# Attention and mixture-of-experts layer on one core: scores from fp32 rows in two float32r parts instead of bf16 rows in three parts

## The chip, the cores and the metric

The kernel runs on one core of a Trainium2 chip. The metric is the device time of one execution in microseconds (us); the median of three executions is given. The profile is of one further execution, taken by the hardware profiler.

## The reference, cut to what matters

`x` is 8 batches of 1024 tokens with 128 features, all in fp32. There are 16 heads of 8 features.

```python
qkv = einsum('bnc,cd->bnd', x, w_qkv)          # 128 x 384
q, k, v = split in 16 heads of 8;  q = q * 8 ** -0.5
attn = softmax(einsum('bhnd,bhmd->bhnm', q, k))
x = layernorm(x + (attn @ v) @ w_proj + b_proj)
x = layernorm(x + shared_ffn(x) + sum over the top 2 of 8 experts of gate * expert(x))
```

## The kernel before, in words

The work is four blocks, one behind the other; every engine meets the others at the end of each.

**The front** (lines 140 to 367) goes through the 8 batches. For each, ScalarE's queue loads x (L254), TensorE makes q and k transposed (features on partitions, 1024 tokens in the free dimension; L221, eight instruction records a batch) and v (L226), ScalarE copies q and k out of PSUM (L275) and v into `v_all` (L288). A bf16 product alone would be too coarse for the scores, so q and k are cut into three bf16 parts each: ScalarE casts the high part (L281), VectorE subtracts it (L302), GpSimd makes the middle part (L365), VectorE the low part (L307). SyncE stores the parts to DRAM in the order in which the score product wants them as rows (L200: 3 stores for q, 6 for k, 256 KB each), 48 rows a head and 8 more for a shift. The shift is an upper bound of each query's scores: VectorE takes the largest |k| of each feature (L316), ScalarE multiplies |q| with it (L264, tile `bound`), and SyncE stores it as 8 rows of q beside the parts (L203); k has -1 in those rows, so the score product subtracts the bound. TensorE sums the bound by head (L241, `bound_sums`, placed behind the next batch's v product and ahead of the batch after that), VectorE takes its largest value (L327), and after the last batch one number `loose` says whether any bound is above 30 (L332 to L336).

**The exact maxima** (lines 382 to 469) are computed only where `loose` is set. With these inputs it is not: each engine reads the number and goes on.

**The attention** (lines 472 to 622) goes through 16 iterations of two groups of four heads. TensorE computes transposed scores a pair of heads at a time (L552): 56 rows for each head, one head at partition 0 and one at 64, so that two products share the array. ScalarE takes the exponential of a pair, 1024 columns (L603); TensorE weighs v with the fp32 result (L567), four heads side by side in 32 columns each. A step is two pairs, four score products and four weighings; TensorE's order is written by hand: the two score pairs three ahead, then the weighing, and once in 8 steps a transpose of the finished outputs (L575). There are 512 steps. VectorE copies and normalises an output chunk once in 8 steps (L612 to L619). SyncE loads the rows of a group from DRAM two groups ahead (`load_rows`, 8 DMAs a group), and in the first iteration the nine weights of the tail and the first x tile (L508 to L513).

**The tail** (`mixed_tail`) does the projection, the norms and the experts.

The steps of the prediction touch these lines:

```python
sp.wait_ge(split, count(it, 4, 2 * u + s + 1))               # L197, ahead of the stores L200
wait(act, stored[v], ...)                                    # L263, ahead of bound L264
pe.wait_ge(bound_out, count(it, 2, u + 1))                   # L237, ahead of the sums L241
for p in (2 * s + PAIRS_IN_FLIGHT, 2 * s + PAIRS_IN_FLIGHT + 1):   # L584
    score_pair(it, p)
weigh(it, s)                                                 # L587
```

Of the kernel before, what the change touches and what calls it, by code (L numbers as in the profile page):

```python
# [6 lines left out]
BF16 = mybir.dt.bfloat16  # L7
ALU = mybir.AluOpType
# [4 lines left out]
PARTS = 6  # L13
# [9 lines left out]
def count(it, per, k):  # L23

    return it * per + k
# [9 lines left out]
def rounds(eng, n, body):  # L35

    body(0, True, n == 1)
    if n > 2:
        with eng.Fori(1, n - 1) as it:
            body(it, False, False)  # L40
    if n > 1:
        body(n - 1, False, True)

# [23 lines left out]
def seq_postln_moe_kernel(nc: bass.Bass, xT, x, w_qkv, w_proj, b_proj, router_wT, router_bias,  # L67
# [10 lines left out]
    ROWS = D * PARTS + D  # L78
    SHIFT = D * PARTS
# [10 lines left out]


    Q_PARTS = (0, 1, 2)
    K_PARTS = (2, 1, 1, 0, 0, 0)
    Q_SHIFT = D * len(Q_PARTS)
    Q_RUNS = ((0, 0, D), (D, 0, 2 * D), (3 * D, 0, Q_SHIFT))
    Q_RUNS_SHIFTED = Q_RUNS[:2] + ((3 * D, 0, Q_SHIFT + D),)
    K_RUNS = ((0, 0, SHIFT),)

    q_rows = nc.dram_tensor("q_rows", [B * HEADS, Q_SHIFT + D, N], BF16, kind="Internal").ap()
    k_rows = nc.dram_tensor("k_rows", [B * HEADS, SHIFT, N], BF16, kind="Internal").ap()  # L100

    with ExitStack() as top:
# [13 lines left out]
        q_sb = sb("q_sb", [P, 2, 2, N], BF16)  # L116
        k_sb = sb("k_sb", [P, 2, 2, N], BF16)

# [18 lines left out]
        v_zero = sem("v_zero")  # L137


        with ExitStack() as ctx:  # L140
            w_sb = sb("w_sb", [C, 3 * C], ctx=ctx)
            x_sb = sb("x_sb", [C, 2, N], ctx=ctx)
            qk = sb("qk", [C, 2, 2, N], ctx=ctx)
            rest = sb("rest", [C, 2, N], ctx=ctx)
            parts = sb("parts", [C, 2, 2, 3, N], BF16, ctx=ctx)
            minus1 = sb("minus1", [D, 2, N], BF16, ctx=ctx)
            m_ones = sem("m_ones", ctx)
            k_ones = sem("k_ones", ctx)
            STORES = len(Q_PARTS) + len(K_PARTS) + 1
# [3 lines left out]
            bound = sb("bound", [C, 2, N], BF16, ctx=ctx)  # L153
# [6 lines left out]
            bound_out = sem("bound_out", ctx)  # L160
            bound_mm = sem("bound_mm", ctx)
# [11 lines left out]
            hi_out = sem("hi_out", ctx)  # L173
            split = sem("split", ctx)
            rest_out = sem("rest_out", ctx)
            mid_out = sem("mid_out", ctx)
            stored = [sem(f"stored{i}", ctx) for i in range(2)]
# [7 lines left out]
            @block.sync  # L185
            def _(sp):
                sp.dma_start(w_sb[:], w_qkv).then_inc(w_in, 16)

                sp.wait_ge(m_ones, 1)
                for hh in range(2):  # L190
                    for u in range(2):
                        sp.dma_start(k_sb[64 * hh + SHIFT:64 * hh + ROWS, u], minus1[:]).then_inc(k_ones, 16)

                def body(it, first, last):
                    for u in range(2):
                        for s, (rows, order) in enumerate(((q_rows, Q_PARTS), (k_rows, K_PARTS))):
                            sp.wait_ge(split, count(it, 4, 2 * u + s + 1))  # L197

                            for t, part in enumerate(order):
                                sp.dma_start(rows[bass.ds((it * 2 + u) * HEADS, HEADS), t * D:(t + 1) * D, :],  # L200
                                             parts[:, u, s, part]).then_inc(stored[u], 16)
                        sp.wait_ge(bound_out, count(it, 2, u + 1))
                        sp.dma_start(q_rows[bass.ds((it * 2 + u) * HEADS, HEADS), Q_SHIFT:Q_SHIFT + D, :],  # L203
                                     bound[:, u]).then_inc(stored[u], 16)
                rounds(sp, B // 2, body)
                sp.wait_ge(k_ones, 64)
                for u in range(2):
                    sp.wait_ge(stored[u], B // 2 * STORES * 16)

            @block.tensor  # L210
            def _(pe):
# [23 lines left out]
                def bound_sums(it, u):  # L235

                    pe.wait_ge(bound_out, count(it, 2, u + 1))  # L237
# [7 lines left out]
                rounds(pe, B // 2, body)  # L245
# [4 lines left out]
            def _(act):  # L250
# [7 lines left out]
                def bounds(it, u):  # L258
# [27 lines left out]

# [6 lines left out]
                rounds(act, B // 2, body)  # L293
# [3 lines left out]
            def _(dve):  # L297
                def take_rest(it, u, s):
                    dve.wait_ge(hi_out, count(it, 4, 2 * u + s + 1))

                    wait(dve, split, count(it, 4, 2 * u + s - 1))
                    dve.tensor_tensor(rest[:, s], qk[:, u, s], parts[:, u, s, 0], ALU.subtract).then_inc(rest_out, 1)  # L302

                def take_lo(it, u, s):
                    dve.wait_ge(mid_out, count(it, 4, 2 * u + s + 1))
                    dve.wait_ge(rest_out, count(it, 4, 2 * u + s + 1))
                    dve.tensor_tensor(parts[:, u, s, 2], rest[:, s], parts[:, u, s, 1],  # L307
                                      ALU.subtract).then_inc(split, 1)
# [15 lines left out]
                def largest(it, u):  # L324

                    dve.wait_ge(bound_mm, count(it, 2, u + 1))
# [3 lines left out]
                rounds(dve, B // 2, body)  # L330
# [8 lines left out]
            def _(pool):  # L339
                pool.memset(ident[:], 1.0).then_inc(id_one, 1)  # L340
                pool.wait_ge(id_one, 1)
                pool.affine_select(out=ident[:], in_=ident[:], compare_op=ALU.is_equal, fill=0.0, base=0,
# [757 lines left out]
```

## Time and profile before

| what | us |
|---|---|
| median of three runs (lowest, highest) | 1465.99 (1465.6, 1466.1) |
| profiled execution: span from first to last instruction | 1462.4 |
| front, to the last store's issue | 0 to 99.2 |
| block change and number `loose` read | to 107.3 |
| attention, first exponential | 115.6 |
| attention, last exponential starts | 1053.5 |
| tail | 1058 to 1462.4 |

The profiled execution has no time of its own beside the three runs; its span lies 3.6 us below their median, and that much stands around the span. ScalarE is busy 1145.7 us of the span, TensorE 1323.8 us (matmuls are pipelined, and their records overlap), VectorE 510.3 us, GpSimd 135.6 us. The shares are means over stages with different limits, so they are read stage by stage.

### The profile page before, as it was taken

How to read it: one execution, taken by the hardware profiler on the slowest of the kernel's cores; microseconds unless marked ns; L12 is line 12 of the kernel's file. 1: busy time of each engine (PE TensorE's matmuls, PEld its weight loads, DVE VectorE, ACT ScalarE, POOL GpSimd, SP SyncE). 2: the span in 40 equal slices, each digit the busy share in tenths (PEclk: the TensorE clock that was granted, in tenths of full speed). 3: DMA queues.
4: the chain of work that ended last, by engine and by line, in shares of the span. 5: the costliest groups of instructions: out<-in, count | busy, mean ns of one | idle time of the engine just before them, and what ended most of it. 6: DMA issues, size and time to landing. Idle time of an engine off the chain costs nothing. (4 is left out here: it accounts for less than half of the span.)

```text
span 1462.4 us, 25743 instructions
## 1 busy us (share of the span) xinstructions
PE 1323.8 (91%) x8674; PEld 490.3 (34%) x8674; DVE 510.3 (35%) x1603; ACT 1145.7 (78%) x1337; POOL 135.6 (9%) x176
## 2 busy tenths in 40 slices
PE   6728999999999999999999999999899999999997
PEld 3412222222222222222222222222266666666665
DVE  6950101010101010101000000000169999899998
ACT  5538999999999999999999999999834434343442
POOL 5440000000000000000000000000011212121210
PEclk8869999999999999999999999999999999999999
DMA  6964100010011000100010001000000101010100
GB/s 197 289 216 102 41 25 23 25 45 23 23 26 44 23 23 23 47 23 23 23 47 23 23 23 47 23 23 24 7 9 15 30 14 29 14 29 14 29 15 22
DMA packets 49923, 63.19 MB, mean 43 GB/s; under 512 B 5952, under 2 KB 25280, under 8 KB 49888
## 3 DMA queue, kind: packets, MB, share of 16 engines
q1 hardware_dynamic: 48736, 58.55, 14.3%
q10 hardware_dynamic: 1152, 4.19, 0.8%
q8 instruction: 19, 0.31, 0.1%
q14 instruction: 16, 0.13, 0.0%
HBM read 37.43 MB, written 25.17 MB: 43 GB/s over the span
## 5 line engine op out<-in xcount | busy, mean ns | idle before, releaser
L603 ACT ACTIVATE p_sb<-psum 128x1024 f32<-128x1024 f32 x1024 | 938.9, 1342 | 23.1 <-PE psum L552 23.1
L567 PE MATMUL psum<-p_sb,v_w 128*32 128x512 f32 x4096 | 546.3, 605 | 0.4 <-ACT p_sb L603 0.4
L552 PE MATMUL psum<-q_sb,k_sb 56*128 56x512 bf16 x2048 | 371.2, 386 | 55.4 <-ACT p_sb L603 12.3
L552 PEld LDWEIGHTS psum<-q_sb,k_sb 56*128 56x128 bf16 x2048 | 92.9, 93 | 556.7 <-ACT p_sb L603 543.4
L612 DVE COPY o_sb<-psum 128x512 f32<-128x512 f32 x64 | 44.3, 692 | 652.4 <-PE psum L567 652.4
L933 ACT ACTIVATE act_h<-psum 128x512 f32<-128x512 f32 x128 | 75.1, 597 | 139.2 <-PE psum L827 139.0
L1021 DVE SCALAR_TENSOR_TENSOR acc<-psum,comb,acc 128x128 f32<-128x128 f32 x512 | 143.9, 343 | 12.8 <-DVE acc L1021 3.0
L849 PEld LDWEIGHTS psum<-e,act_h 128*128 128x128 f32 x1024 | 130.6, 191 | 42.9 <-issue 40.6
L849 PE MATMUL psum<-e,act_h 128*128 128x128 f32 x1024 | 137.6, 278 | 0.2
L827 PE MATMUL psum<-x1T,e 128*128 128x512 f32 x256 | 130.2, 599 | 0.5 <-DVE silu L1042 0.5
L567 PEld LDWEIGHTS psum<-p_sb,v_w 128*32 128x32 f32 x4096 | 80.6, 108 | 132.9 <-issue 127.1
L523 POOL COPY v_w<-v_all 128x256 f32 (+1 forms) x32 | 12.9, 402 | 892.9 <-PE psum L567 878.1
L615 DVE RECIPROCAL r_sb<-psum 128x16 f32<-128x16 f32 x64 | 16.4, 257 | 220.0 <-PE psum L575 220.0
L827 PE MATMUL psum<-x1T,s 128*128 128x512 f32 x128 | 67.8, 616 | 3.7 <-DVE silu L1042 2.9
L771 POOL TENSOR_TENSOR rstd<-ve,neg_half 128x4 f32<-128x4 f32 x32 | 32.5, 1014 | 277.9 <-DVE ve L959 277.9
L365 POOL TENSOR_TENSOR parts<-qk,parts 128x1024 bf16<-128x1024 f32 x16 | 48.8, 3061 | 37.8 <-ACT parts L281 37.8
L575 PEld LDWEIGHTS psum<-ident,o_sb 128*128 128x128 f32 x256 | 26.8, 140 | 54.5 <-issue 52.8
L933 ACT ACT_TABLE_LOAD x16 | 20.5, 1283 | 31.2 <-PE psum L827 31.1
L221 PE MATMUL psum<-x_sb,w_sb 128*128 128x512 f32 x64 | 39.1, 767 | 5.4 <-DMA x_sb<-in_xT 5.4
L827 PEld LDWEIGHTS psum<-x1T,e 128*128 128x128 f32 x256 | 39.1, 191 | 11.6 <-DVE silu L1042 10.1
L575 PE MATMUL psum<-ident,o_sb 128*128 128x128 f32 x256 | 42.0, 286 | 0.8 <-DVE o_sb L612 0.8
L923 ACT ACTIVATE sig<-psum 128x512 f32<-128x512 f32 x32 | 19.0, 594 | 20.6 <-PE psum L827 14.4
(90 smaller groups left out, 724.7 us busy)
## 6 DMA issues: line engine op xcount, KB each, us to landing
k_rows<-parts SPq DMA_DIRECT2D x48, 256.0 KB, 3.8
k_sb<-k_rows SPq DMA_DIRECT2D x64, 192.0 KB
q_sb<-q_rows SPq DMA_DIRECT2D x64, 128.0 KB
q_rows<-parts SPq DMA_DIRECT2D x24, 256.0 KB, 3.0
x_sb<-in_xT ACTq DMA_DIRECT2D x8, 512.0 KB, 5.1
q_sb<-q_rows SPq DMA_DIRECT2D x64, 64.0 KB
x_t<-in_x SPq DMA_DIRECT2D x16, 256.0 KB, 2.8
result<-o_t SPq DMA_DIRECT2D x16, 256.0 KB, 2.3
```

The lines of the kernel that those rows point to most:

```text
L221: mm = pe.matmul(qk_ps[:, s, c * NC:(c + 1) * NC], w_sb[:, s * C:(s + 1) * C], x_sb[:, u, c * NC:(c + 1) * NC], start=True, stop=True)
L365: pool.tensor_tensor(parts[:, u, s, 1], qk[:, u, s], parts[:, u, s, 0], ALU.subtract).then_inc(mid_out, 1)
L552: mm = pe.matmul(psum[:, 2 * slot(p) + hh], k_sb[rows, u, pair, t * P:(t + 1) * P], q_sb[rows, u, pair, c * NC:(c + 1) * NC], start=True, ...
L567: mm = pe.matmul(psum[32 * j:32 * j + 32, 6 + o % 2], v_w[:, u, t, j, :], p_sb[:, s % EXP_SLOTS, j, :], start=(t == 0), stop=(t == NT - 1))
L575: mm = pe.transpose(psum[:, 6 + o % 2, t * P:(t + 1) * P], o_sb[:, o % 2, t * P:(t + 1) * P], ident[:])
L603: act.activation(p_sb[:, s % EXP_SLOTS, 2 * pair:2 * pair + 2, :], psum[:, 2 * slot(p):2 * slot(p) + 2, :], ACT.Exp).then_inc(exps, 1)
L612: dve.tensor_copy(o_sb[:, o % 2], psum[:, 6 + o % 2]).then_inc(o_out, 1)
L771: pool.tensor_tensor(rstd_2[:, which], ve_2[:, which], neg_half[:], ALU.pow).then_inc(std_out[which], 1)
L827: pe.matmul(psum[:, H_BANKS[n % 3]], weights, x1T[:, u], start=True, stop=True).then_inc(up, 1)
L849: mm = pe.matmul(y[:, t], act_h[:, (n - 1) % 3, tok], e2[:, n - 1], start=True, stop=True)
L933: act.activation(act_h[:, e % 3], psum[:, H_BANKS[(2 * SB + e) % 3]], ACT.Gelu).then_inc(gelu_out, 1)
L1021: ins = dve.scalar_tensor_tensor(out=acc[:, v, t], in0=y[:, t], scalar=comb[:, t, n - 1:n], in1=acc[:, v, t], op0=ALU.mult, op1=ALU.add)
```

## The change

q and k stay in SBUF in fp32 for all batches (`qk_all`). Each is cut into two float32r parts, high and low, by two VectorE instructions, and the score is the sum of three products (high times high, low times high, high times low): 24 rows a head, with the 8 shift rows 32. The four heads of a group lie at partitions 0, 32, 64 and 96. In the front only batch 0 is cut and stored; batch b + 1 is cut by VectorE inside the attention, after the first and the second output chunk of batch b's first iteration, and stored by SyncE between its loads (six stores of 512 KB). The shift rows are stored in the front for all batches as before, now 512 KB each. The bound is written as float32r, and a new VectorE copy makes the bf16 tile `coarse` for `bound_sums`. k's rows of the first two groups are loaded within the front. A group's rows come with one DMA for q and four for k. The -1 rows are a GpSimd memset of all of `k_sb`, the zeros of `v_w` move from GpSimd to VectorE, and the loops of the front are unrolled. `attn_all` becomes a view of `v_all`. The block of the exact maxima is rewritten to read `qk_all`. The tail is as it was.

```diff
-    ROWS = D * PARTS + D
-    SHIFT = D * PARTS
+    ROWS = 32
+    SHIFT = D * PRODUCTS
...
+    HI, LO = 0, 1
+    Q_ORDER = (HI, LO, HI)
+    K_ORDER = (HI, HI, LO)
+
+    q_rows = nc.dram_tensor("q_rows", [B * HEADS, ROWS, N], F32, kind="Internal").ap()
+    k_rows = nc.dram_tensor("k_rows", [B * HEADS, SHIFT, N], F32, kind="Internal").ap()
...
+        qk_all = sb("qk_all", [P, B, 2, N])
         v_all = sb("v_all", [P, GROUPS // 2, 2, NT, GROUP * D])
-        attn_all = sb("attn_all", [P, GROUPS // 2, 2, CH, CT, GROUP * D])
+        attn_all = v_all[:].rearrange("p a b (c t) d -> p a b c t d", c=CH)
...
-        q_sb = sb("q_sb", [P, 2, 2, N], BF16)
-        k_sb = sb("k_sb", [P, 2, 2, N], BF16)
+        q_sb = sb("q_sb", [P, 2, N])
+        k_sb = sb("k_sb", [P, 2, N])
+        parts = sb("parts", [P, 2, 2, N], F32R)
...
+        def split_parts(dve, b, s, n):
+
+            dve.wait_ge(q_stored if s == 0 else k_stored, 16 * PRODUCTS * b) if n else None
+            dve.tensor_copy(parts[:, s, HI], qk_all[:, bass.ds(b, 1), s].rearrange("p o n -> p (o n)")).then_inc(hi_out, 1)
+            dve.wait_ge(hi_out, b * 2 + s + 1)
+            dve.tensor_tensor(parts[:, s, LO], qk_all[:, bass.ds(b, 1), s].rearrange("p o n -> p (o n)"),
+                              parts[:, s, HI], ALU.subtract).then_inc(lo_out, 1)
+
+
+        def store_parts(sp, b, s):
+
+            sp.wait_ge(lo_out, b * 2 + s + 1)
+            rows, order, done = ((q_rows, Q_ORDER, q_stored), (k_rows, K_ORDER, k_stored))[s]
+            for t, part in enumerate(order):
+                sp.dma_start(rows[bass.ds(b * HEADS, HEADS), t * D:(t + 1) * D, :],
+                             parts[:, s, part].bitcast(F32)).then_inc(done, 16)
+
+        def load_k(sp, g, u):
+
+            if isinstance(g, int) and g == 0:
+                sp.wait_ge(k_ones, 1)
+            for j in range(GROUP):
+                sp.dma_start(k_sb[ROWS * j:ROWS * j + SHIFT, u],
+                             k_rows[bass.ds(g * GROUP + j, 1)].rearrange("h r n -> (h r) n")).then_inc(k_in[u], 16)
 
         with ExitStack() as ctx:
             w_sb = sb("w_sb", [C, 3 * C], ctx=ctx)
             x_sb = sb("x_sb", [C, 2, N], ctx=ctx)
...
+                        sp.dma_start(q_rows[bass.ds((it * 2 + u) * HEADS, HEADS), SHIFT:ROWS, :],
+                                     bound[:, u].bitcast(F32)).then_inc(shift_stored[u], 16)
+                        if first and u == 0:
+                            store_parts(sp, 0, 0)
+                            store_parts(sp, 0, 1)
+                        if first and u == 1:
+                            sp.wait_ge(k_stored, 16 * PRODUCTS)
+                            load_k(sp, 0, 0)
+                            load_k(sp, 1, 1)
+                unrolled(B // 2, body)
                 for u in range(2):
-                    sp.wait_ge(stored[u], B // 2 * STORES * 16)
...
-                                       bound[:, u % 2, c * NC:(c + 1) * NC], start=True, stop=True)
+                                       coarse[:, u % 2, c * NC:(c + 1) * NC], start=True, stop=True)
...
-                    wait(act, stored[v], count(it + (u - v) // 2, STORES * 16, 0))
-                    act.activation(bound[:, v], qk[:, v, 0], ACT.Abs, scale=k_abs[:, v:v + 1]).then_inc(bound_out, 1)
+                    wait(act, shift_stored[v], count(it + (u - v) // 2, 16, 0))
+                    wait(act, coarse_out, count(it, 2, u - 1))
+                    act.activation(bound[:, v], qk_all[:, bass.ds(it * 2 + u, 1), 0].rearrange("p o n -> p (o n)"),
+                                   ACT.Abs, scale=k_abs[:, v:v + 1]).then_inc(bound_out, 1)
...
-                            wait(act, bound_out, count(it, 2, u - 1))
-                            wait(act, mid_out, count(it, 4, 2 * u + s - 3))
-                            act.activation(qk[:, u, s], qk_ps[:, s], ACT.Copy,
+                            act.activation(qk_all[:, bass.ds(it * 2 + u, 1), s].rearrange("p o n -> p (o n)"),
+                                           qk_ps[:, s], ACT.Copy,
                                            scale=scale if s == 0 else 1.0).then_inc(qk_out, 1)
-                            act.wait_ge(qk_out, count(it, 4, 2 * u + s + 1))
-                            if not first:
-
-                                act.wait_ge(stored[u], count(it, STORES * 16, 0))
-                            act.activation(parts[:, u, s, 0], qk[:, u, s], ACT.Copy).then_inc(hi_out, 1)
                             if s == 0 and not (first and u == 0):
                                 bounds(it, u - 1)
...
+                dve.memset(v_w[:], 0.0).then_inc(v_zero, 1)
+                dve.wait_ge(v_zero, 1)
+                dve.memset(v_w[:, :, :, :, D:D + 1], 1.0).then_inc(v_zero, 1)
...
-                        take_rest(it, u, 0)
-                        take_rest(it, u, 1)
-                        take_lo(it, u, 0)
-                        dve.tensor_reduce(k_abs[:, u:u + 1], qk[:, u, 1], AX.X, ALU.max,
-                                          apply_absolute_value=True).then_inc(k_abs_out, 1)
-                        take_lo(it, u, 1)
+                        dve.wait_ge(qk_out, count(it, 4, 2 * u + 2))
+
+                        wait(dve, bound_out, count(it, 2, u - 1))
+                        dve.tensor_reduce(k_abs[:, u:u + 1],
+                                          qk_all[:, bass.ds(it * 2 + u, 1), 1].rearrange("p o n -> p (o n)"),
+                                          AX.X, ALU.max, apply_absolute_value=True).then_inc(k_abs_out, 1)
+                        if first and u == 0:
+                            split_parts(dve, 0, 0, False)
+                            split_parts(dve, 0, 1, False)
                         if not (first and u == 0):
...
+                    v = u % 2
+                    dve.wait_ge(bound_out, count(it, 2, u + 1))
+
+                    wait(dve, bound_mm, count(it, 2, u - 1))
+                    dve.tensor_copy(coarse[:, v], bound[:, v].bitcast(F32)).then_inc(coarse_out, 1)
...
-                            pool.wait_ge(hi_out, count(it, 4, 2 * u + s + 1))
-                            pool.tensor_tensor(parts[:, u, s, 1], qk[:, u, s], parts[:, u, s, 0],
-                                               ALU.subtract).then_inc(mid_out, 1)
...
+                pool.memset(k_sb[:], -1.0).then_inc(k_ones, 1)
...
+                def load_q(g, u):
+
+                    sp.dma_start(q_sb[:, u], q_rows[bass.ds(g * GROUP, GROUP)].rearrange(
+                        "h r n -> (h r) n")).then_inc(q_in[u], 16)
+
+                def body(b, first, last):
+                    for h in range(2):
+                        it = b * 2 + h
+                        for u in range(2):
+
+                            wait(sp, scores, count(it, PAIRS, (u + 1) * PAIRS // 2 - PAIRS))
+                            if h == 0 and u == 0 and not first:
+                                sp.wait_ge(q_stored, 16 * PRODUCTS * (b + 1))
+                                sp.wait_ge(k_stored, 16 * PRODUCTS * (b + 1))
+                            load_q(2 * it + u, u)
+                            if not (first and h == 0):
+                                load_k(sp, 2 * it + u, u)
+                        if h == 0 and not last:
+                            store_parts(sp, b + 1, 0)
+                            store_parts(sp, b + 1, 1)
+                        if first and h == 0:
...
-                        pe.wait_ge(rows_in[u], count(it + nxt, LOADED, LOADED))
+                        pe.wait_ge(q_in[u], count(it + nxt, 16, 16))
+                        pe.wait_ge(k_in[u], count(it + nxt, K_LOADS, K_LOADS))
...
-                        rows = slice(64 * hh, 64 * hh + ROWS)
-                        mm = pe.matmul(psum[:, 2 * slot(p) + hh], k_sb[rows, u, pair, t * P:(t + 1) * P],
-                                       q_sb[rows, u, pair, c * NC:(c + 1) * NC], start=True, stop=True)
+                        j = 2 * pair + hh
+                        rows = slice(ROWS * j, ROWS * (j + 1))
+                        mm = pe.matmul(psum[:, 2 * slot(p) + hh], k_sb[rows, u, t * P:(t + 1) * P].bitcast(F32R),
+                                       q_sb[rows, u, c * NC:(c + 1) * NC].bitcast(F32R),
+                                       start=True, stop=True)
...
+                            if h == 0 and o < 2 and not last:
+                                split_parts(dve, b + 1, o, True)
```

## Rows read from the trace of the kernel before

**Rows 1.** The page of the profile: busy us (share of the span) and instructions by engine.

```profile
PE 1323.8 (91%) x8674; PEld 490.3 (34%) x8674; DVE 510.3 (35%) x1603; ACT 1145.7 (78%) x1337; POOL 135.6 (9%) x176
```

**Rows 2.** Stretches view, 60 to 80 us: length, then busy us (count) of each engine, clock, DMA share, GB/s.

```profile
60.00:80.00 20.00, 15.60 (x65) 8.92 (x64) 16.99 (x13) 12.30 (x19) 12.36 (x4) 0.91 0.96 308
```

**Rows 3.** Line 603 alone, the exponentials, durations in ns and idle time before them.

```profile
L603 ACT ACTIVATE p_sb<-psum x1024: 1017/1347/1447, 115.6 to 1053.5; 128x1024 f32<-128x1024 f32 x171
  PE psum L552: 23.1, 2
```

**Rows 4.** Timeline of TensorE in the attention: start us, us, what.

```profile
399.85 0.66 PE L575 MATMUL psum<-ident,o_sb 128*128 128x128 f32 x4
400.44 0.60 PE L552 MATMUL psum<-q_sb,k_sb 56*128 56x512 bf16 x4
400.97 1.07 PE L567 MATMUL psum<-p_sb,v_w 128*32 128x512 f32 x8
401.97 0.62 PE L552 MATMUL psum<-q_sb,k_sb 56*128 56x512 bf16 x4
403.52 0.91 PE L552 MATMUL psum<-q_sb,k_sb 56*128 56x512 bf16 x4
```

**Rows 5.** Groups of instructions by line, 0 to 200 us: weight loads.

```profile
L552 PEld LDWEIGHTS psum<-q_sb,k_sb 56*128 56x128 bf16 x186 | 8.3, 93 | 52.1 <-ACT p_sb L603 48.5 <-issue 2.9
L226 PEld LDWEIGHTS psum<-w_sb,x_sb 128*128 128x128 f32 x128 | 15.6, 192 | 3.8 <-issue 3.8
```

**Rows 6.** Timeline, the second batch of the front.

```profile
12.13 3.60 PE L221 MATMUL psum<-x_sb,w_sb 128*128 128x512 f32 x8
14.05 1.02 ACT L275 ACTIVATE qk<-psum 128x1024 f32<-128x1024 f32 x1
15.56 1.95 PE L226 MATMUL psum<-w_sb,x_sb 128*128 128x128 f32 x16
20.71 0.60 PE L241 MATMUL psum<-bound,head_of 128*16 128x512 bf16 x2 [3.19 <-ACT bound L264]
```

**Rows 7.** Groups of instructions by line, 0 to 200 us: VectorE and ScalarE.

```profile
L302 DVE TENSOR_TENSOR rest<-qk,parts 128x1024 f32<-128x1024 f32 x16 | 28.5, 1798 | 18.3 <-ACT parts L281 18.1
L316 DVE TENSOR_REDUCE k_abs<-qk 128x1 f32<-128x1024 f32 x8 | 9.6, 1205 | 0.0
L264 ACT ACTIVATE bound<-qk,k_abs 128x1024 bf16<-128x1024 f32 x8 | 9.1, 1138 | 8.1 <-DVE k_abs L316 8.1
L612 DVE COPY o_sb<-psum 128x512 f32<-128x512 f32 x5 | 3.5, 692 | 73.9 <-PE psum L567 73.9
```

**Rows 8.** Timeline, the end of the front and the start of the attention.

```profile
96.08 1.21 DVE L327 TENSOR_REDUCE b_max<-psum 16x1 f32<-16x1024 f32 x1 [1.20 <-PE psum L241]
97.93 0.15 DVE L336 CAST loose<-psum 1x1 int32<-1x1 f32 x1 [0.28 <-PE psum L247]
98.50 0.72 SPq L203 DMA_DIRECT2D q_rows<-bound  x1
107.35 6.21 PE L536 MATMUL psum<-v_all,ident 128*128 128x512 f32 x10 [9.46 <-PEq L382]
115.58 4.69 ACT L603 ACTIVATE p_sb<-psum 128x1024 f32<-128x1024 f32 x5 [22.75 <-PE psum L552]
120.94 0.43 SPq L513 DMA_DIRECT2D x_t<-in_x  x1
```

**Rows 9.** The tile bound, stores of its rows.

```profile
DMA to landing us min/median/max: 3.4/4.7/6.9
```

**Rows 10.** Timeline of TensorE, the bound sums of two batches, with the idle time ahead.

```profile
64.84 0.60 PE L241 MATMUL psum<-bound,head_of 128*16 128x512 bf16 x2 [2.05 <-ACT bound L264]
74.90 0.60 PE L241 MATMUL psum<-bound,head_of 128*16 128x512 bf16 x2 [2.35 <-ACT bound L264]
```

**Rows 11.** Stretches of 2 us behind them: TensorE busy us (count), clock, DMA share, GB/s.

```profile
65.00:67.00 2.00, 2.00 (x5) 0.84 1.00 303
75.00:77.00 2.00, 2.00 (x6) 1.00 0.98 298
```

More of the change, by code:

```diff
@@ L7 @@
 BF16 = mybir.dt.bfloat16
+F32R = mybir.dt.float32r
 ALU = mybir.AluOpType
@@ L42, in rounds, with unrolled @@
         body(n - 1, False, True)
+def unrolled(n, body):
+    for i in range(n):
+        body(i, i == 0, i == n - 1)
 class Chain:
@@ L172, in seq_postln_moe_kernel @@
             v_out = sem("v_out", ctx)
[L173 to L177, printed above, removed]
+            shift_stored = [sem(f"shift_stored{i}", ctx) for i in range(2)]
             id_one = sem("id_one", ctx)
@@ L187, in _ @@
                 sp.dma_start(w_sb[:], w_qkv).then_inc(w_in, 16)
[L189 to L192, printed above, removed]
                 def body(it, first, last):
                     for u in range(2):
[L196 to L201, printed above, removed]
-                        sp.wait_ge(bound_out, count(it, 2, u + 1))
[L203 to L206, printed above, removed]
+                        sp.wait_ge(bound_out, count(it, 2, u + 1))
+                        sp.dma_start(q_rows[bass.ds((it * 2 + u) * HEADS, HEADS), SHIFT:ROWS, :],
[8 more added lines that the diff above has]
+                unrolled(B // 2, body)
                 for u in range(2):
-                    sp.wait_ge(stored[u], B // 2 * STORES * 16)
+                    sp.wait_ge(shift_stored[u], B // 2 * 16)
             @block.tensor
@@ L400, in _ @@
             def _(sp):
-                def body(it, first, last):
-                    for u in range(2):
-                        wait(sp, s_mm, count(it, 2 * TILES, (u - 1) * TILES))
-                        load_rows(sp, q_rows, Q_RUNS, q_sb, u, it, qk_in[u])
-                        load_rows(sp, k_rows, K_RUNS, k_sb, u, it, qk_in[u])
+                def body(b, first, last):
+                    for g in range(GROUP):
+                        wait(sp, s_mm, count(b, GROUP * TILES, g * TILES))
+                        for s, dst in enumerate((qm, km)):
+                            for j in range(GROUP):
+                                rows = slice((g * GROUP + j) * D, (g * GROUP + j + 1) * D)
+                                sp.dma_start(dst[ROWS * j:ROWS * j + D],
+                                             qk_all[rows, bass.ds(b, 1), s].rearrange(
+                                                 "p o n -> p (o n)")).then_inc(qk_in, 16)
@@ L407, in _, with body @@
                 with sp.If(sp.value_load(loose[:], min_val=0, max_val=HEADS) > 0):
-                    rounds(sp, ITS, body)
+                    rounds(sp, B, body)
             @block.tensor
             def _(pe):
-                def body(it, first, last):
-                    for u in range(2):
-                        pe.wait_ge(qk_in[u], count(it, LOADED, LOADED))
+                def body(b, first, last):
+                    for g in range(GROUP):
+                        u = g % 2
+                        pe.wait_ge(qk_in, count(b, GROUP * LOADED, (g + 1) * LOADED))
@@ L422, in body @@
                                 mm = pe.matmul(s_ps[:, i % 2, c * NC:(c + 1) * NC],
-                                               q_sb[rows, u, pair, t * P:(t + 1) * P],
-                                               k_sb[rows, u, pair, c * NC:(c + 1) * NC], start=True, stop=True)
+                                               qm[rows, t * P:(t + 1) * P],
+                                               km[rows, c * NC:(c + 1) * NC], start=True, stop=True)
                             mm.then_inc(s_mm, 1)
-                        pe.wait_ge(s_max, count(it, 2 * TILES, (u + 1) * TILES))
@@ L437, in _, with body @@
                 chain = Chain(dve, m_step)
-                def body(it, first, last):
-                    chain.begin(it, first)
-                    for u in range(2):
+                def body(b, first, last):
+                    chain.begin(b, first)
+                    for g in range(GROUP):
+                        u = g % 2
                         for i in range(TILES):
                             j, t = divmod(i, NT)
-                            dve.wait_ge(s_mm, count(it, 2 * TILES, u * TILES + i + 1))
+                            dve.wait_ge(s_mm, count(b, GROUP * TILES, g * TILES + i + 1))
@@ L445, in body @@
                             dve.tensor_reduce(mx[:, u, t, j:j + 1], s_ps[:, i % 2], AX.X,
                                               ALU.max).then_inc(s_max, 1)
[L447 to L449 removed]
+                        dve.wait_ge(m_tr, count(b, GROUP, g + 1))
+                        wait(dve, m_store, count(b, 64, 16 * g))
                         chain.step(dve.tensor_copy(shift[:, 0], t_ps[0:GROUP]))
[L451 removed]
```

164 lines of the change are left out of this document (65 added, 99 removed).

## The prediction

> **What bounds the kernel now.** I read the page first. TensorE shows the largest share [rows 1], but its records overlap, so the share doesn't say who bounds. The stretches by time split the span in three. From the exponentials' line [rows 3] the attention is ScalarE's: 1024 instructions start between 115.6 and 1053.5 us, so one takes 937.9 / 1023 = 0.917 us and a step of two 1.834 us, and ScalarE stood idle ahead of them for 23.1 us in all, nearly the whole of it before the first one [rows 8]. No wait of the attention can be removed; only its start can move, or TensorE can become slower than 1.834 us a step. The tail is not touched. What is left is the time ahead of the first exponential, 115.6 us.
>
> In that front, 60 to 80 us stands for the middle [rows 2]: the DMA engines are 0.96 busy at 308 GB/s, VectorE 85%, ScalarE 62%. Ten stores of 256 KB and an x load of 0.5 MB are 3.1 MB a batch, which is 10 us at 308 GB/s. The bound sums of batch 0 start at 20.7 [rows 6]; those of batch 7 end as its maximum starts, at 96.1 [rows 8], so begin near 95.0, and the seven periods between are 10.6 us each. So the front is held by the stores, with VectorE close behind.
>
> **What the change removes.** Seven eighths of the part stores, 72 of 80 stores less the batch that is left: now 24.7 MB pass in the front. After: eight shift stores of 0.5 MB, six part stores of 0.5 MB, 4.2 MB of x, 0.8 MB of k rows, 12.2 MB or 40 us at 308 GB/s. All 16 casts of ScalarE, all GpSimd subtractions, and 28 of 32 VectorE subtractions go too. A VectorE subtraction beside GpSimd's took 1.80 us on average, a pass of the same size beside nothing 1.21 [rows 7]; the slow form goes with its neighbour. The DMA engines stop binding, and **a chain through four engines is late next**, since TensorE's bound sums of batch n - 1 stand ahead of batch n + 1's product, and now wait for VectorE's `coarse`, which VectorE does only after the |k| maximum of batch n.
>
> Its length, from the start of a batch's q product: q copied out from +1.92 us, for 1.02 [rows 6]: +2.94. Then on ScalarE the bound of the batch before, 1.14 [rows 7], and the k copy, 1.02: +5.15 with the semaphores. |k| maximum 1.21 [rows 7]: +6.4. `coarse`: no row shows a one-input VectorE pass over 1024 fp32 in SBUF. The ends are 0.69 us, the copy of 512 elements, and 1.21, the reduction of 1024 [rows 7]; it shares size with one and kind with the other, so I take the middle, 0.95: +7.35. The sums let the next product start 0.55 us later: **7.9 us a batch** in place of 10.6.
>
> The first two batches: their products run as now, to 17.5 us [rows 6]. VectorE has k of batch 0 at 11.9 and does |k| (13.1), the two splits (0.95 + 1.23 each, 17.5), |k| of batch 1 (18.7), `coarse` (19.65). Batch 2 starts near 20.25 and batch 7 at 20.25 + 5 x 7.9 = 59.75. Its last sums: those of batch 6 at 67.2 to 67.75, their maximum to 69.0, `coarse` to 69.95, the sums to 70.6, and from the start of the last maximum to the end of `loose` 2.0 us as now (96.08 to 98.08 [rows 8]): 72.6. The last shift store is issued at about 68 and lands by 71.4 to 75 [rows 9], even with that.
>
> From there to the attention: now its blocks begin 8.85 us after the issue of the last store (98.50 to 107.35 [rows 8]), of which at least 3.4 are the landing [rows 9]: 5.4 us stay, 78.2. The score products now start only after the loads; afterwards k is there already and one q load of 0.5 MB lands within the 6.2 us of the warm-up products [rows 8], so the first exponential comes 6.7 us in, where it now takes 8.25: 84.9. Against 115.6 that is 30.7 us.
>
> **TensorE's clock** takes some back. A wait of 2.05 us ahead of the sums at 64.84 was followed by a granted clock of 0.84 in the next stretch, one of 2.35 at 74.90 by 1.00 [rows 10, 11]. Gaps of about 2.2 us stand in each new period, so I count two of six batches partly at 1.2 GHz, at 2 us each (a product stretch at the full 2.4 took 3.6 [rows 6], all of it at half would take 6.9): minus 4. **The front gives 26.7 us.** Ends: five more or less for `coarse` and the split copies (ten on the path, 0.26 each way is 2.6) and the clock (0 to 14).
>
> **What the attention gains and loses.** When TensorE catches up after a transpose, its steps follow at 1.53 and 1.55 us (400.44, 401.97, 403.52 [rows 4]), of which the four score products take 0.53 to 0.55 and the weighings 1.0. Slack against ScalarE is 0.29 a step, less 0.59 for a transpose in eight steps: 0.22. A score product of 512 columns stays one pass if float32r runs as bf16 does; then the cost is nothing, hidden behind ScalarE. The other end is fp32: eight records of 512 columns in 3.60 us are 0.43 us each at full clock, and an fp32 product is two of them [rows 6], four times bf16's 0.21. I take bf16's end: the reduced form needs neither of fp32's extra records, and fp32 already feeds four-byte columns at one a cycle in each of its passes, so width alone is no brake. The Trainium skill, FP8 and Floating Point Precision, TensorE Precision Notes, has reduced-precision fp32 read four bytes and cut to FP22, and true fp32 take four passes; no row here shows the former. By the one the sum above stands, by the other rival 1 holds.
>
> The weight load of 128 columns is 93 ns in bf16 and 192 in fp32 [rows 5]; four such a step cost 0.4 more only if none is hidden, and most lie behind running products: zero, with 0 to 0.4 as ends. The four heads now have their own quarter of the array, which can let the second pair overlap the first: a gain of up to 0.2 us of TensorE time a step, worth nothing under ScalarE.
>
> VectorE's splits (two of about 2.2 us a batch) fall in gaps of 14.7 us between output chunks. SyncE now waits for them: the second chunk is weighed after 16 steps (29.3 us), copied, turned two steps later and normalised (5.5 us), then split (2.2), so it is 37 us into an iteration when it goes on to the next group's load, which is needed three pairs ahead of the next iteration, near 56. In the first iteration the nine weights and x stand between: they end 5.8 us after the first exponential now [rows 8], a series of some 6 us. So 37 + 2 + 6 + 3 for the loads' issue is 48, and with a landing of up to 6.9 [rows 9] 55: hidden, by little. 4.3 MB from 37 on take 14 us at 308 GB/s, to 51. A wait of 0 to 3 us, once; I take 0. In later batches 7 us more are free.
>
> **Sum:** 1462.4 - 26.7 = 1435.7 of span, 1465.99 - 26.7 = **1439.3**, the span lying 3.6 below the median. From 1432 (cheap copies, no cold batch) to 1450 (dear copies, most batches cold).
>
> **Rivals.** (1) **TensorE becomes the bound of the attention.** Its place is the score product, its price each pass beyond the first: from 0.22 us a step it is seen, and from 0.22 + 26.7 / 512 = 0.27 on the kernel is slower than before. Two passes not overlapped, or four passes with the two pairs overlapped, add 0.43: 0.20 x 512 = 105 us over ScalarE's, 1465.99 - 26.7 + 105 = 1545; four passes one after the other add 1.28: 543 us, 1982. For it speaks that the rows' four-byte products all have the double record; against it, what is said above. 0.13. (2) **Weight loads bare.** All four of a step at 192 ns and none hidden: 0.4 - 0.22 = 0.18 x 512 = 92, 1531. Against it: in the catch-up steps the bf16 loads leave no more than 0.1 at each change of form. 0.03. The Trainium skill, TensorE: Matmul & The Clock Gate, Weight-path perf modes, grants the fast weight load to 128 columns of a type that is not FP32, which speaks for it; the 93 ns of bf16 here are no quarter of fp32's 192. (3) **The front is paced by a cold TensorE** in all six periods, 2.8 us each: 17 in place of 4, gain 14, 1452. For it: the 0.84; against: the 1.00 behind a longer gap. 0.10. (4) **The loads come late in each batch**, because stores and splits are queued before them: 3 us in each of 7 batches gives 1460; the slack above speaks against. 0.04. (5) The VectorE copies run at two elements a cycle: 0.69, gain 29.3, 1436.7. 0.35 of the forecast's chance, and within its range. The Trainium skill, VectorE: DVE Perf Modes, The perf-mode tier table, has an fp32 copy in SBUF at the double rate and subtraction and reduction at the single one; the 1.21 of the reduction agrees. By it the sum would be some 2.6 us lower.
>
> **How the numbers follow.** The forecast 0.70, rivals 0.13, 0.03, 0.10, 0.04. A measurement can tell about 0.2%, 3 us, from no change. Faster is the forecast, (3) and most of (4), 0.83; within 0.2% the rest of (4), 0.01; slower (1) and (2), 0.16. The range from 1430 to 1461 holds nearly all of the forecast, of (3) and of (4), and leaves (1) and (2) out.
>
> **What would show it.** First exponential at 85 us (80 to 97); sums of the front 7.9 us apart; DMA share in the front about half; ScalarE without idle between exponentials, and their starts 938 us apart; one record of about 0.2 us for each score product. The prediction is wrong if the exponentials stretch over more than 945 us, or if score products have two records each.

## The result, and the profile after

The changed kernel takes 1429.22 us (median of four, 1428.95 to 1429.62) against 1465.88 us (median of four, 1465.6 to 1466.1): a ratio of 0.9755, 95% interval 0.9741 to 0.9769, 36.7 us faster. The prediction said 1439.3 us and a range from 1430 to 1461: the sign held, the time lies 0.8 us below the range and 10.1 us below the forecast.

The page after, busy us by engine, answers to [rows 1]:

```profile
span 1427.7 us, 25347 instructions
PE 1360.4 (95%) x8674; PEld 569.7 (40%) x8674; DVE 489.2 (34%) x1613; ACT 1129.8 (79%) x1321; POOL 84.9 (6%) x158
```

TensorE is busier by its records and the kernel is faster: the share of a pipelined engine is not where the time is. The stretches of the front after (length, busy us with counts of the five engines, clock, DMA share, GB/s) answer to [rows 2]:

```profile
20.00:40.00 20.00, 17.16 (x75) 9.98 (x74) 7.28 (x7) 11.29 (x17) 0.00 (x0) 1.00 0.94 314
40.00:60.00 20.00, 15.74 (x65) 8.65 (x65) 9.10 (x9) 10.27 (x20) 0.00 (x0) 1.00 0.48 152
```

From 20 to 40 us the stores of batch 0 keep the DMA engines 0.94 busy; from 40 us they are half idle, and VectorE works 9 us of 20 in place of 17. The granted clock is 1.00 in both stretches. One period of the new chain, timeline after (start us, us, what), answers to [rows 6]:

```profile
27.62 3.70 PE L243 MATMUL psum<-x_sb,w_sb 128*128 128x512 f32 x8
...
29.65 1.02 ACT L296 ACTIVATE qk_all<-psum 128x1024 f32<-128x1024 f32 x1 [2.72 <-PE psum L243]
30.57 1.14 ACT L287 ACTIVATE bound<-qk_all,k_abs 128x1024 fp32r<-128x1024 f32 x1
...
31.61 1.02 ACT L296 ACTIVATE qk_all<-psum 128x1024 f32<-128x1024 f32 x1
32.65 1.22 DVE L323 TENSOR_REDUCE k_abs<-qk_all 128x1 f32<-128x1024 f32 x1 [3.71 <-ACT qk_all L296]
...
33.79 0.68 DVE L340 CAST coarse<-bound 128x1024 bf16<-128x1024 f32 x1
...
34.53 0.60 PE L263 MATMUL psum<-coarse,head_of 128*16 128x512 bf16 x2 [1.42 <-DVE coarse L340]
```

Read the starts: each step begins where the one before it ends. The order is the one that the prediction laid out, and the period is 7.43 us (27.62 to 35.06) where it said 7.9. `coarse` takes 0.68 us where 0.95 was taken, and TensorE waits 1.42 us ahead of the sums where 2.2 was expected.

The exponentials and the score products, each line alone (ns min/median/max, first and last start), answer to [rows 3] and [rows 5]:

```profile
L612 ACT ACTIVATE p_sb<-psum x1024: 1017/1132/1232, 81.3 to 1020.5; 128x1024 f32<-128x1024 f32 x171
  PE psum L560: 17.5, 3
```

```profile
L560 PEld LDWEIGHTS psum<-q_sb,k_sb x2048: 181/181/285, 80.7 to 1019.9; 32*128 32x128 f32 x187
L560 PE MATMUL psum<-q_sb,k_sb x2048: 392/496/792, 80.7 to 1019.9; 32*128 32x512 f32 x187
```

The first exponential starts at 81.3 us in place of 115.6, and the series lasts 939.2 us in place of 937.9. A float32r product is one record, not two, but the record is 496 ns long where that of the bf16 product before was 386. Its weight load is 181 ns, nearly fp32's 192 and twice bf16's 93 [rows 5]. ScalarE stands idle for neither once the first steps are past. Behind a transpose TensorE catches up in this order (timeline of TensorE after, to be read beside [rows 4]):

```profile
102.78 0.66 PE L584 MATMUL psum<-ident,o_sb 128*128 128x128 f32 x4
103.36 0.51 PE L560 MATMUL psum<-q_sb,k_sb 32*128 32x512 f32 x4
103.80 1.07 PE L576 MATMUL psum<-p_sb,v_w 128*32 128x512 f32 x8
104.80 0.72 PE L560 MATMUL psum<-q_sb,k_sb 32*128 32x512 f32 x4
```

From scores to scores 1.44 us in place of 1.53. The first four score products, with records of 0.49 us each, fill only 0.51 us together, so both pairs start at once, and the weighing follows 0.44 us behind their start. Before, four records of 0.39 us filled 0.60, so the second pair started 0.2 us behind the first. The likely reason is that each head now has its own 32 rows of the array; no run tests it. A pair by itself has become dearer. Timelines of TensorE, the changed kernel and then one with bf16 scores (`bf16_k_once`, below), both at full clock:

```profile
83.26 0.50 PE L560 MATMUL psum<-q_sb,k_sb 32*128 32x512 f32 x2 [0.42 <-ACT p_sb L612]
83.69 1.07 PE L576 MATMUL psum<-p_sb,v_w 128*32 128x512 f32 x8
```

```profile
107.15 0.39 PE L552 MATMUL psum<-q_sb,k_sb 56*128 56x512 bf16 x2 [0.53 <-ACT p_sb L603]
107.47 1.06 PE L567 MATMUL psum<-p_sb,v_w 128*32 128x512 f32 x8
```

From the pair's start to the weighing 0.43 us in place of 0.32. The loads differ by 0.09 us, which may be most of that; no run separates it.

### The profile page after: what moved, and what is told of

It reads as the page before. It is cut to its first block and busy times, and to the rows that moved or that the text cites. A ratio compares the mean times of both kernels' runs of the same rounds, so it can differ in the third digit from the quotient of the medians.

```text
span 1427.7 us, 25347 instructions
## 1 busy us (share of the span) xinstructions
PE 1360.4 (95%) x8674; PEld 569.7 (40%) x8674; DVE 489.2 (34%) x1613; ACT 1129.8 (79%) x1321; POOL 84.9 (6%) x158
## 5 line engine op out<-in xcount | busy, mean ns | idle before, releaser
L560 PE MATMUL psum<-q_sb,k_sb 32*128 32x512 f32 x2048 | 419.1, 496 | 7.4 <-ACT p_sb L612 6.8
L560 PEld LDWEIGHTS psum<-q_sb,k_sb 32*128 32x128 f32 x2048 | 175.9, 182 | 480.3 <-ACT p_sb L612 472.4
L840 PEld LDWEIGHTS psum<-x1T,e 128*128 128x128 f32 x256 | 39.1, 191 | 11.6 <-DVE silu L1055 10.1
L243 PE MATMUL psum<-x_sb,w_sb 128*128 128x512 f32 x64 | 31.4, 636 | 5.6 <-DMA x_sb<-in_xT 5.6
L296 ACT ACTIVATE qk_all<-psum 128x1024 f32<-128x1024 f32 x16 | 16.3, 1020 | 24.0 <-PE psum L243 24.0
```

The source lines that it names most:

```text
L243: mm = pe.matmul(qk_ps[:, s, c * NC:(c + 1) * NC], w_sb[:, s * C:(s + 1) * C], x_sb[:, u, c * NC:(c + 1) * NC], start=True, stop=True)
L560: mm = pe.matmul(psum[:, 2 * slot(p) + hh], k_sb[rows, u, t * P:(t + 1) * P].bitcast(F32R), q_sb[rows, u, c * NC:(c + 1) * NC].bitcast(F32 ...
L840: pe.matmul(psum[:, H_BANKS[n % 3]], weights, x1T[:, u], start=True, stop=True).then_inc(up, 1)
```

## The experiments

The kernel before, run on the same chip beside them, took 1465.07 us with `coarse_twice`, `coarse_first`, `scores_fp32` and `stores_in_front`, and 1464.81 us with the other four.

**A longer wait ahead of the sums** (`coarse_twice`):

```diff
+            coarse_step = sem("coarse_step", ctx)
...
+                    dve.tensor_copy(coarse[:, v], bound[:, v].bitcast(F32)).then_inc(coarse_step, 1)
+                    dve.wait_ge(coarse_step, it * 2 + u + 1)
                     dve.tensor_copy(coarse[:, v], bound[:, v].bitcast(F32)).then_inc(coarse_out, 1)
```

> The changed kernel with the bf16 copy coarse made twice in a row, so that TensorE waits some 2.1 us in place of 1.4 ahead of each bound sum. If the front is the chain of four engines, each of the 8 copies puts 0.72 us on the path: first exponential at 87.0 us in place of 81.3, time 1435.0. If, as the prediction counted, gaps of about 2 us also make the granted clock fall in some batches, up to 2 us more for each such batch: 1437 to 1447, and the clock of the front below 1.00. If the DMA queue holds the front and not the chain: no change, 1429.

1443.4 us (1441.86 to 1446.17). The first exponential starts at 93.2 us, 11.9 later than after the change, of which the copies are 5.8. The rest is the clock, in the front and again in the warm-up products (7.39 us in place of 6.05). TensorE's timeline, two batches:

```profile
20.13 0.60 PE L264 MATMUL psum<-coarse,head_of 128*16 128x512 bf16 x2 [2.14 <-DVE coarse L343]
20.66 3.70 PE L244 MATMUL psum<-x_sb,w_sb 128*128 128x512 f32 x8
...
28.29 0.60 PE L264 MATMUL psum<-coarse,head_of 128*16 128x512 bf16 x2 [2.15 <-DVE coarse L343]
28.82 5.40 PE L244 MATMUL psum<-x_sb,w_sb 128*128 128x512 f32 x8
```

Behind equal waits of 2.14 and 2.15 us the eight records take 3.70 us once and 5.40 the next time. The stretches of 20 us show what was granted:

```profile
20.00:40.00 20.00, 15.81 (x58) 8.49 (x59) 8.74 (x10) 8.48 (x14) 0.00 (x0) 0.91 0.91 296
40.00:60.00 20.00, 15.73 (x54) 8.29 (x54) 7.45 (x8) 8.64 (x15) 0.00 (x0) 0.84 0.44 139
```

Three of the six batches behind the first two ran partly at 1.2 GHz, 1.7 us each. The effect that the prediction's clock term stands for is real: it came with waits of 2.1 us, and with the 1.4 us that the changed kernel has it did not. Nothing was run between the two. The chain also shows: every copy's time went into the period (8.16 us from 20.13 to 28.29, in place of 7.43). The DMA queue doesn't hold the front.

**The copy ahead of the maximum** (`coarse_first`), so that the sums are ready when TensorE reaches them:

```diff
                     for u in range(2):
+                        if not (first and u == 0):
+                            take_coarse(it, u - 1)
                         dve.wait_ge(qk_out, count(it, 4, 2 * u + 2))
...
+                        take_coarse(it, 1)
                         largest(it, 1)
```

> The changed kernel with VectorE's bf16 copy coarse of batch n - 1 put ahead of the maximum of |k| of batch n. If the chain through coarse sets the period, TensorE no longer waits for it: period 6.1 us (its own work) in place of 7.4, seven times, some 9 us less, time 1420.5, first exponential at 72.5 us. If ScalarE or the x loads are next behind it, half of that: 1425. If the DMA queue holds the front: no change, 1429.

1424.64 us (1423.61 to 1427.0), ratio 0.973 (0.9716 to 0.9743), first exponential at 75.55 us: 5.7 us earlier, between the first two expectations. The period is 5.95 us where nothing else comes in, but not everywhere; timeline of this kernel:

```profile
31.05 3.70 PE L243 MATMUL psum<-x_sb,w_sb 128*128 128x512 f32 x8 [0.80 <-DMA x_sb<-in_xT]
...
34.70 1.15 ACT L287 ACTIVATE bound<-qk_all,k_abs 128x1024 fp32r<-128x1024 f32 x1 [0.60 <-DMA q_rows<-bound]
...
42.18 1.15 ACT L287 ACTIVATE bound<-qk_all,k_abs 128x1024 fp32r<-128x1024 f32 x1 [1.98 <-DMA q_rows<-bound]
```

An x load arrives late behind the stores of batch 0, and two shift stores land late, because SyncE issues them behind its wait for the k stores and its eight k loads.

**Plain fp32 score products** (`scores_fp32`), the first rival's price:

```diff
-                        mm = pe.matmul(psum[:, 2 * slot(p) + hh], k_sb[rows, u, t * P:(t + 1) * P].bitcast(F32R),
-                                       q_sb[rows, u, c * NC:(c + 1) * NC].bitcast(F32R),
+                        mm = pe.matmul(psum[:, 2 * slot(p) + hh], k_sb[rows, u, t * P:(t + 1) * P],
+                                       q_sb[rows, u, c * NC:(c + 1) * NC],
```

> The changed kernel with the score products in plain fp32 on the same rows. It prices the passes that the prediction's first rival feared. Four passes with the two pairs of heads overlapping in their quarters of the array: 0.85 us for the scores, 1.0 for the weighings, step 1.95 to 2.0 in place of 1.834, time near 1520. Four passes and no overlap: step 2.8, time near 1930. Either way float32r must be the one-pass form, with one record for a product where fp32 shows two.

1628.72 us, a single execution. The line of the exponentials, and TensorE's timeline:

```profile
L612 ACT ACTIVATE p_sb<-psum x1024: 1016/1023/1058, 81.2 to 1220.8; 128x1024 f32<-128x1024 f32 x171
  PE psum L560: 134.5, 276
```

```profile
401.12 1.31 PE L560 MATMUL psum<-q_sb,k_sb 32*128 32x512 f32 x8
402.37 1.07 PE L576 MATMUL psum<-p_sb,v_w 128*32 128x512 f32 x8
403.36 1.14 PE L560 MATMUL psum<-q_sb,k_sb 32*128 32x512 f32 x8
404.43 1.06 PE L576 MATMUL psum<-p_sb,v_w 128*32 128x512 f32 x8
```

Twice the records, and the attention lasts 1139.6 us in place of 939.2: ScalarE now waits 276 times. The scores take 1.07 to 1.25 us a step, between full overlap (0.85) and none (1.7) of products counted at 0.43 us a record, and the step 2.23 us (1139.6 / 512). Neither expectation's figure held. The rival was a real danger: fp32 scores, with their second records and second weight loads, cost 200 us here. Float32r needs one record a product; the case of two float32r passes, which the rival also priced, didn't occur and has no measured price.

**All parts in the front** (`stores_in_front`, `stores_in_front_2buf`): the new row format without the move into the attention.

```diff
-                        if first and u == 0:
-                            store_parts(sp, 0, 0)
-                            store_parts(sp, 0, 1)
+                        store_parts(sp, it * 2 + u, 0)
+                        store_parts(sp, it * 2 + u, 1)
```

and VectorE's `split_parts` likewise in every batch, with both calls taken out of the attention.

> The changed kernel with the parts of all eight batches cut and stored in the front, none in the attention. If the gain came from taking the stores out of the front and the DMA engines bind, 34 MB at some 308 GB/s take 110 us: first exponential near 130 us, time 1475 to 1480, slower than the kernel before. If VectorE or the chain of engines had been the bound and the new row format were what helps, only 3.8 us of VectorE a batch come on: 1429 to 1455.

1540.9 us (1539.59 to 1542.02), some 60 us above the higher expectation, and not by its mechanism: the DMA share (the last figure but one) is not near 1 but, from 100 to 120 us, 0.46.

```profile
100.00:120.00 20.00, 7.97 (x26) 4.13 (x26) 5.01 (x6) 4.18 (x7) 0.00 (x0) 0.67 0.46 154
```

The one buffer `parts` made a cycle that I had overlooked: VectorE waits for the stores of the batch before to land, 8 us in its timeline, while everything else waits for VectorE.

```profile
26.42 0.69 DVE L154 CAST parts<-qk_all 128x1024 fp32r<-128x1024 f32 x1 [8.22 <-DMA q_rows<-parts]
```

So it didn't test what it was made for, and I gave `parts` two buffers:

```diff
-        parts = sb("parts", [P, 2, 2, N], F32R)
...
+            parts = sb("parts", [P, 2, 2, 2, N], F32R, ctx=ctx)
```

> As stores_in_front (all parts cut and stored in the front, none in the attention), with two buffers for the parts, so that a batch's cut no longer waits for the batch before to land. If the DMA engines are then the bound of this front, 34 MB at 310 to 330 GB/s: 103 to 110 us from 16 us on, first exponential at 132 to 140 us, time 1477 to 1487, 12 to 20 us slower than the kernel before: the float32r rows give nothing without being moved out of the front. If the waits for landings hold it again: above 1500.

1482.17 us (1480.16 to 1482.28), ratio 1.0113 (1.0098 to 1.0129), first exponential at 134.3 us, the number expected of a front that the DMA engines bind. They are busy enough for it:

```profile
40.00:60.00 20.00, 14.45 (x48) 7.57 (x46) 8.03 (x9) 7.98 (x13) 0.00 (x0) 0.76 0.94 312
60.00:80.00 20.00, 10.83 (x30) 5.11 (x31) 11.82 (x13) 4.90 (x10) 0.00 (x0) 0.75 0.90 323
```

But the mechanism is shown only in part, for between 20 and 111 us no engine waits for a DMA. Timeline of TensorE:

```profile
50.54 1.02 PE L265 MATMUL psum<-coarse,head_of 128*16 128x512 bf16 x2 [4.91 <-DVE coarse L341]
51.49 6.08 PE L245 MATMUL psum<-x_sb,w_sb 128*128 128x512 f32 x8
...
64.26 1.02 PE L265 MATMUL psum<-coarse,head_of 128*16 128x512 bf16 x2 [4.91 <-DVE coarse L341]
...
127.15 6.64 PE L537 MATMUL psum<-v_all,ident 128*128 128x512 f32 x10 [16.07 <-PEq L370]
```

The period of 13.7 us is the chain again, longer by the two splits that VectorE makes in each batch (3.7 us) and by products at the low clock (6.1 us in place of 3.7). The stores fall behind it: `loose` is read at 111.3 us, and the attention begins 15.9 us later where the changed kernel needs 5.3. So of the 53 us between the first exponentials of the two kernels some 42 are the longer chain, clock included, and 10.5 the stores that were left over. At a share of 0.90 to 0.94 the DMA engines could not have gone much faster either; the run doesn't separate the two bounds.

What it does show: without the move the kernel is 17 us slower than before, and moving the stores and the cuts together gives 53 us. The rows are not smaller: a head's rows in DRAM are 224 bytes a token (32 rows for q and 24 for k, four bytes each) in place of 160 (32 and 48, two bytes each).

**k's parts stored once in the kernel before** (`bf16_k_once`): what held the old front.

```diff
-    K_PARTS = (2, 1, 1, 0, 0, 0)
+    K_PARTS = (2, 1, 0)
...
-    K_RUNS = ((0, 0, SHIFT),)
+    K_RUNS = ((0, 0, 2 * D), (2 * D, D, 2 * D), (4 * D, 2 * D, D), (5 * D, 2 * D, D))
```

> The kernel before, with each of k's three bf16 parts stored once (3 stores a batch for k in place of 6) and repeated by the loads (8 DMAs a group for k in place of 2). It asks what held the front of the kernel before. If the part stores on the DMA engines: 0.79 MB a batch less, 2.6 us at 308 GB/s, the period of the front falls from 10.6 to about 9 (VectorE is next, 85% busy), 11 us less, and 3 us more for the longer series of loads ahead of the first exponential: time 1457. If VectorE and GpSimd held it: period unchanged, and only the loads are added: 1468.

1455.05 us (1452.81 to 1456.66), ratio 0.9936 (0.9921 to 0.9952). The sums of the eight batches stand from 20.78 to 86.89 us, a period of 9.4 in place of 10.6, and the next bound is the one named:

```profile
40.00:60.00 20.00, 14.54 (x55) 7.93 (x56) 20.00 (x14) 13.57 (x20) 11.00 (x5) 0.91 0.80 252
```

VectorE 20.00 of 20, DMA 0.80. The old front's own trace says the same by its waits, from 15 to 100 us (total, times, longest, in us):

```profile
ACT parts L281 <- DMA q_rows<-bound: 21.2, 6, 5.2
```

ScalarE could not write a batch's parts before an earlier batch's stores had landed. The stores held the old front, with VectorE 1.2 us a batch behind them; the change had to relieve both, and did.

**The k loads later, and fewer warm-up products** (`k_loads_later`, `k_loads_later_warm3`), on top of `coarse_first`:

```diff
-                        if first and u == 1:
+                        if it == 2 and u == 1:
                             sp.wait_ge(k_stored, 16 * PRODUCTS)
```

and in the second of the two kernels alone

```diff
-WARM_UP = 5
+WARM_UP = 3
```

> As coarse_first, with SyncE's wait for the k stores and its eight k loads moved from batch 1 to batch 5 of the front, so that the shift store of batch 1 and those behind it are no longer held up. In coarse_first ScalarE's bound waited 0.6 and 2.0 us for them. If that wait is what kept the period above 6 us: 2.5 us less, time 1422. If the x load that TensorE waited for is the rest: another 0.8 stays. If nothing: 1424.6.

> As k_loads_later, with 3 warm-up products in place of 5 ahead of the first scores. The q load of 0.5 MB lands about 4 us after its issue, k is there already, and five products at half clock take 7.4 us in coarse_first. If the warm-up is what the first exponential waits for: 5.1 us in place of 7.4, up to 2.3 us less, time 1420. If the clock comes up only with the work done, the first steps run at half clock and ScalarE waits 1 to 2 us for them: no change, 1422.

1422.86 us (1421.35 to 1423.33), ratio 0.9711 (0.9697 to 0.9724), and 1419.96 us (1418.67 to 1420.44), ratio 0.9692 (0.9679 to 0.9706). The second starts its scores 5.0 us into the attention in place of 6.6, and pays 0.43 us of it back in one wait of ScalarE. In the first of them ScalarE no longer waits for the shift stores, but the wait for the x load grew from 0.80 to 1.59 us, the first exponential comes only 0.3 us earlier than with `coarse_first` (75.2 us), and the intervals of the two ratios overlap: the 1.8 us between their medians are not clear of noise. In the second, waits of 0.25 us for x and 1.08 us for a shift store remain. Against the changed kernel the last one is clear: 9 us less by the two ratios (0.9755 and 0.9692, some 0.6%).

## Why the prediction was wrong in size and right in direction

**What bounds the kernel before: right.** `bf16_k_once` moves the front with the bytes stored, the waits of ScalarE for landings say the same, and the attention keeps ScalarE's pace, 0.92 us an exponential, in both kernels.

**The chain that comes next: right in its order, too long in its steps.** The first exponential was put at 84.9 us and, with 4 us for the clock, at 88.9; it came at 81.3. Four terms make up these 7.6 us.

- *The clock, 4 us.* The prediction counted two cold batches of six for gaps of about 2.2 us. The gap was 1.42 us, the granted clock of those batches stayed at 1.00, and the term measured nothing. `coarse_twice` brings the gap to 2.14 and the cold batches back. This is the step that failed first: the gap was derived from the chain, so it held the chain's errors, and an effect that either sets in or stays away was entered as a fixed sum.
- *The one-input copies, 1.9 us.* 0.68 us each in place of 0.95. The prediction took the middle between 0.69 and 1.21; its fifth rival had 0.69. It counted ten on the path, and seven shortened it. The three of the first two batches gave nothing, since the third batch's product starts at 20.20 us where 20.25 was predicted: the first product's k came 0.4 us later than taken, and VectorE then waited 0.5 us for ScalarE's copy of the next k. The Trainium skill, VectorE: DVE Perf Modes, The perf-mode tier table, puts an fp32 copy in SBUF at twice the rate of a subtraction. Here the cast takes 0.68 us and the subtraction of the same size 1.22, so the trace agrees.
- *Hand-overs, 1.3 us.* Durations were added end to end. In the period above, the next instruction of an engine starts 0.92 us after one that is recorded with 1.02, and 1.14 after one with 1.22: records on one engine overlap by 0.1 us. That is 0.2 us in each of five periods and 0.3 behind the last.
- *The way into the attention, 0.4 us.* Half of it is a slip of addition, 72.6 and 5.4 entered as 78.2.

**The end of the front: right.** Apart from the slip, from the end of `loose` (69.4) to the attention 5.3 us, predicted 5.4; from there to the first exponential 6.5, predicted 6.7.

**The attention: right in its bound, not in the product.** One record a product, no wait of ScalarE for it in the steady part, and the once tight group load was issued by 51.6 us after the first exponential (predicted 48) without a wait. But the product was taken to be bf16's, a record of about 0.2 us, with its loads hidden. A pair holds TensorE 0.43 us ahead of the weighing in place of 0.32, and that TensorE is no slower in the catch-up step (1.44 us in place of 1.53) is due to the two pairs starting at once, which the prediction named as possible and priced at nothing. ScalarE waited 1.4 us near the start, where the granted clock was 0.50 (86 to 90 us); `before` had 0.4 there. The series is 1.3 us longer for it, and what follows it 1.7 us shorter.

**The base: 2.1 us.** The sum subtracted the gain from a median that stood 3.6 us above the profiled span. In eighteen later executions of the kernel before, span and time differ by 1.9 to 2.0 us, in the changed kernel by 1.6. So not all of the 3.6 us stood around the span: the profiled execution was itself some 1.6 us faster than the median one. With the net 0.4 us of the attention and the tail this completes the 10.1.

**Rivals.** The first did not come true; with fp32 scores its mechanism is there, and the price is neither of the two named, 105 or 543 us, but 200. The Trainium skill, FP8 and Floating Point Precision, TensorE Precision Notes, separates fp32 read at reduced precision from true fp32 with four passes. `scores_fp32` against the changed kernel, two records and 1.07 to 1.25 us of scores a step against one record and 0.44, agrees that these are two forms; it doesn't count the passes. Of the second's condition the slow loads were met, 181 ns, and the bare ones not: ScalarE waited for none. The third and the fourth did not occur: no cold batch from 20 to 60 us, and no wait of TensorE for a load in the attention. The fifth was right, 0.68 us.

**The range** was too high at its low end. The prediction's own cheapest case, cheap copies and no cold batch, was 1432 and so within it; what that case lacked were the hand-overs and the base, 3.4 us together, and they led out of the range by 0.8 us. Cheap copies and a warm clock are not independent either: `coarse_twice` lengthens the same wait, and the clock falls.

## What to carry to other kernels

When a transfer that bounds a stage is moved under a later stage with idle queues, what is left may be a chain of engines, as here; walk it start to start rather than by summed durations, and ask which engine's order puts a short job behind a long one, as `coarse` stood behind the maximum (5.7 us here). Price an effect that depends on a gap only after the gap itself is bounded, and take the base of the sum and the profiled span from the same execution, or give the range room for the difference. And when a stage is moved back or a store added for a test, look at which buffer it waits for: one buffer turned a 12 to 20 us question into 76.

## What the runs showed of the hardware that was not expected

The granted clock of TensorE held at 1.00 in the front from 20 to 60 us, with 1.42 us of waiting in each period of 7.43 us, and fell behind three of six waits of 1.9 to 2.15 us in periods of 8.16 us and more. Four float32r products of 32 rows and 512 columns, two pairs, passed in 0.44 us, while the same four in fp32 took 1.07 to 1.25 us. One float32r pair alone took 0.43 us to the next weighing, hardly less than two pairs together, and a bf16 pair 0.32.
